# Attention and an eight-expert layer in one kernel: sixteen gather buffers, scatters in a row, counts by TensorE, and value jobs moved into attention

## The edit

- `NZ`, the buffers of gathered tiles, goes from 10 to 16. GpSimd gathers tiles 8 to 13 after the last attention step (before: 8 and 9), tiles 14 and 15 behind the first two result scatters, and from result 7 on one tile for each result, nine tiles ahead (before: eight).
- The last batch's eight scatters stand behind the results of tiles 5, 6 and 7 as 4, 3 and 1 (before: 3, 3 and 2 behind 6, 7 and 8, with gathers between them).
- The running token counts of the tiles of a batch are no longer summed by VectorE one tile after another: TensorE adds them in PSUM with four more matmuls; VectorE keeps one sum for each batch.
- Value jobs 2 to 7 (batches 1 to 3), and the split of their inputs into high and low parts, move from the prologue into attention steps 3, 5, 6, 7, 8, 9 and 0 to 2. The sum with the projection bias on GpSimd moves into steps 0 to 3.
- The weights come in four pieces instead of two on each queue. The bias product of the queries, 32 small instructions at the end of the prologue (16 matmuls of one column), becomes 16 matmuls between the weight products, a copy, a transpose and a copy.
- The concatenated outputs of attention keep one batch (`sa`) instead of all.

```diff
@@ -23,11 +23,11 @@
 KF = NK - LEVELS[-2]
-V_ALL_AT = 2 * TB * N + 2 * (JT + 1) * P + 4 * JT + 4 * JT + 3 * N // 2 + N + 8 * JT + H + NT * H
+VC = H * DH + H
+V_ALL_AT = 2 * TB * N + 2 * (JT + 1) * P + 4 * JT + 4 * JT + 3 * N // 2 + N + 8 * JT + H + NT * H + 2 * VC
...
-NZ = 10
-VC = H * DH + H
+NZ = 16
...
@@ -65,6 +65,8 @@
 B1_AT = 22
+X_AT = {b - 1: b for b in range(1, B)}
+V_AT = {3: 2, 5: 3, 6: 4, 7: 5, 8: 6, 9: 7}
...
@@ -307,14 +314,15 @@
         J_B, J_V = H // 2, H // 2 + 1
-        JOBS = J_V + NT // 2
-        V_BANKS = (3, 4, 5, 7)
-        X_SPLIT = (5, 6, 7, 8)
+        PRODUCT_BANKS = (0, 1, 2, 3, 4, 5, 6, 0)
+        MISC_BANK, T_BIAS_BANK = 1, 2
+        V_BANKS = (3, 4)
+        X_SPLIT = 4
...
-            return min(n + 1, J_V)
+            return n + 1
...
@@ -331,8 +339,9 @@
                     (6, "y"): ["R5"], (7, "h"): ["R6"], (7, "y"): ["count"], (8, "h"): ["experts"], (8, "y"): ["slots"]}
-        TILE_POOL = {0: ["V"], 6: [0, 1, 2], 7: [3, 4, 5], 8: [6, 7], 11: ["F"]}
-        TILE_FETCH = {t: [t + 8] for t in range(2, 8)} | {8: [16], 9: [17], 10: [18], 11: [19]} | {t: [t + 8] for t in range(12, NK - 8)}
+        TILE_POOL = {0: ["V"], 5: [0, 1, 2, 3], 6: [4, 5, 6], 7: [7], 10: ["F"]}
+        EARLY_FETCH = range(LEVELS[0], LEVELS[1] - 2)
+        TILE_FETCH = {t: [LEVELS[1] - 2 + t] for t in range(2)} | {t: [t + 9] for t in range(LEVELS[1] - 9, NK - 9)}
...
@@ -350,8 +359,8 @@
             sp.dma_start(cols[:], columns).then_inc(s_cols_in, 16)
-            for i in range(2):
-                sp.dma_start(wkT[:, 8 * i:8 * i + 8, :], wkT_in[:, 8 * i:8 * i + 8, :]).then_inc(s_w_in[i], 16)
+            for i in range(4):
+                sp.dma_start(wkT[:, 4 * i:4 * i + 4, :], wkT_in[:, 4 * i:4 * i + 4, :]).then_inc(s_w_in[i], 16)
...
@@ -523,12 +532,19 @@
-            pool.wait_ge(s_x_in, 16)
-            pool.wait_ge(s_rows_in, 16)
-            for b in range(B):
+            def add_projection_bias(b):
+                if b == 0:
+                    pool.wait_ge(s_x_in, 16)
+                    pool.wait_ge(s_rows_in, 16)
...
+
+            link(pool.memset(bq_at[:], 0.0))
+            pool.wait_ge(s_cols_in, 16)
+            for i in range(4):
+                ins = pool.tensor_copy(bq_at[:, 4 * i:4 * i + 4, i], cols[:, C_BQ + 4 * i:C_BQ + 4 * i + 4])
+            ins.then_inc(s_bq, 1)
...
@@ -545,13 +561,15 @@
                     fetch_tile(FETCH_AT[k])
+                if k in X_AT or k == B - 1:
+                    add_projection_bias(k)
...
-            for t in range(LEVELS[0], NZ):
+            for t in EARLY_FETCH:
...
@@ -570,26 +588,32 @@
         def _(act):
-            for i in range(2):
-                act.dma_start(wqT[:, 8 * i:8 * i + 8, :], wqT_in[:, 8 * i:8 * i + 8, :]).then_inc(s_w_in[i], 16)
+            for i in range(4):
+                act.dma_start(wqT[:, 4 * i:4 * i + 4, :], wqT_in[:, 4 * i:4 * i + 4, :]).then_inc(s_w_in[i], 16)
...
-            for n in range(J_V):
+            def x_hi(b):
+                act.wait_ge(s_xT_in[b], 16)
+                act.activation(xt[0][:, b * N:(b + 1) * N], x_T[:, b * N:(b + 1) * N], ACT.Copy).then_inc(s_xhi, 1)
+
+            for n in range(J_B):
...
-                bk = banks[n % 8]
-                if n < J_B:
-                    act.activation(m_all[:, 2 * n:2 * n + 2, 0, :], bk.rearrange("p (a n) -> p a n", a=2)[:, :, 0:D], ACT.Copy).then_inc(s_sact, 1)
-                else:
-                    act.activation(t_bias[:], bk[:, 0:H], ACT.Copy).then_inc(s_sact, 1)
-                if n in X_SPLIT:
-                    b = X_SPLIT.index(n)
-                    act.wait_ge(s_xT_in[b], 16)
-                    act.activation(xt[0][:, b * N:(b + 1) * N], x_T[:, b * N:(b + 1) * N], ACT.Copy).then_inc(s_xhi, 1)
+                bk = banks[PRODUCT_BANKS[n]]
+                act.activation(m_all[:, 2 * n:2 * n + 2, 0, :], bk.rearrange("p (a n) -> p a n", a=2)[:, :, 0:D], ACT.Copy).then_inc(s_sact, 1)
+                if n == X_SPLIT:
+                    x_hi(0)
+            act.wait_ge(s_tb_ps, 1)
+            act.activation(bq_rows[:], banks[7][:, 0:D], ACT.Copy).then_inc(s_tb_rows, 1)
+            act.wait_ge(s_tb_T, 1)
+            by_head = banks[T_BIAS_BANK][:, 0:P].rearrange("p (a i) -> p i a", a=4)[:, 0:4, :]
+            act.activation(t_bias[:].rearrange("p (i a) -> p i a", a=4), by_head, ACT.Copy).then_inc(s_tb, 1)
...
+                if g == 0:
+                    act.wait_ge(s_tb, 1)
...
@@ -669,6 +693,8 @@
                     save_t_hi(k + 2)
+                if k in X_AT:
+                    x_hi(X_AT[k])
...
@@ -775,49 +803,50 @@
             dve.tensor_copy(rlb_b[:], cols[:, C_RLB:C_RLB + 1].to_broadcast([P, P])).then_inc(s_rw, 1)
-            for n in range(JOBS):
+            def x_lo(b):
+                dve.wait_ge(s_xhi, b + 1)
+                dve.tensor_tensor(xt[1][:, b * N:(b + 1) * N], x_T[:, b * N:(b + 1) * N], xt[0][:, b * N:(b + 1) * N].bitcast(f32),
+                                  ALU.subtract).then_inc(s_xlo, 1)
+
+            def values_of_two_tiles(i, bk):
+                dve.wait_ge(s_fill, J_V + i + 1)
+                v = bk.rearrange("p (a n) -> p a n", a=2)
+                for hh in range(2):
+                    heads = slice(8 * DH * hh, 8 * DH * hh + 8 * DH)
+                    by_head = [w.rearrange("p a (h e) -> p a h e", h=8) for w in
+                               (v[:, :, heads], row_bias[:, R_BV:R_BV + H * DH][:, heads].unsqueeze(1).to_broadcast([P, 2, 8 * DH]))]
+                    dve.tensor_tensor(v_all[:, 8 * hh:8 * hh + 8, 2 * i:2 * i + 2, VW * hh:VW * hh + DH].rearrange("p h a e -> p a h e"),
+                                      *by_head, ALU.add)
+                dve.tensor_tensor(c_s[:, 2 * i:2 * i + 2, :], v[:, :, H * DH:VC],
+                                  c_bias[:].unsqueeze(1).to_broadcast([P, 2, H]), ALU.add).then_inc(s_sdve, 1)
+
+            for n in range(J_B):
...
-                bk = banks[n % 8 if n < J_V else V_BANKS[(n - J_V) % 4]]
-                v = bk.rearrange("p (a n) -> p a n", a=2)
-                if n < J_B:
-                    dve.wait_ge(s_sact, act_done(n))
-                    ins = dve.tensor_copy(vc32[:, H * DH + 2 * n:H * DH + 2 * n + 2], v[:, :, D])
-                    if n == J_B - 1:
-                        dve.wait_ge(s_wv_in, 16)
-                        link(ins)
-                        dve.tensor_copy(vc[0][:], vc32[:]).then_inc(s_vchi, 1)
-                        dve.wait_ge(s_vchi, 1)
-                        dve.tensor_tensor(vc[1][:], vc32[:], vc[0][:].bitcast(f32), ALU.subtract).then_inc(s_vcw, 1)
-                    dve.tensor_tensor(m_all[:, 2 * n:2 * n + 2, 1, :], v[:, :, 0:D],
-                                      m_all[:, 2 * n:2 * n + 2, 0, :].bitcast(f32), ALU.subtract).then_inc(s_sdve, 1)
-                elif n == J_B:
-                    dve.wait_ge(s_sact, act_done(n))
-                    dve.wait_ge(s_rows_in, 16)
-                    dve.tensor_tensor(rbias[:], bk[:, 2 * H:2 * H + E], row_bias[:, R_RB:R_RB + E], ALU.add)
-                    dve.tensor_copy(c_bias[:], bk[:, H:2 * H]).then_inc(s_sdve, 1)
-                    dve.wait_ge(s_sdve, dve_done(n))
-                    dve.wait_ge(s_vzero, 1)
-                else:
-                    i = n - J_V
-                    for hh in range(2):
-                        heads = slice(8 * DH * hh, 8 * DH * hh + 8 * DH)
-                        by_head = [w.rearrange("p a (h e) -> p a h e", h=8) for w in
-                                   (v[:, :, heads], row_bias[:, R_BV:R_BV + H * DH][:, heads].unsqueeze(1).to_broadcast([P, 2, 8 * DH]))]
-                        dve.tensor_tensor(v_all[:, 8 * hh:8 * hh + 8, 2 * i:2 * i + 2, VW * hh:VW * hh + DH].rearrange("p h a e -> p a h e"),
-                                          *by_head, ALU.add)
-                    dve.tensor_tensor(c_s[:, 2 * i:2 * i + 2, :], v[:, :, H * DH:VC],
-                                      c_bias[:].unsqueeze(1).to_broadcast([P, 2, H]), ALU.add).then_inc(s_sdve, 1)
-                    if i == 1:
-                        save_t_lo(0)
-                    elif i == 3:
-                        save_t_lo(1)
-                    elif i == 4:
-                        row_maxima(0)
-                if n in X_SPLIT:
-                    b = X_SPLIT.index(n)
-                    dve.wait_ge(s_xhi, b + 1)
-                    dve.tensor_tensor(xt[1][:, b * N:(b + 1) * N], x_T[:, b * N:(b + 1) * N], xt[0][:, b * N:(b + 1) * N].bitcast(f32),
-                                      ALU.subtract).then_inc(s_xlo, 1)
+                v = banks[PRODUCT_BANKS[n]].rearrange("p (a n) -> p a n", a=2)
+                dve.wait_ge(s_sact, act_done(n))
+                ins = dve.tensor_copy(vc32[:, H * DH + 2 * n:H * DH + 2 * n + 2], v[:, :, D])
+                if n == J_B - 1:
+                    dve.wait_ge(s_wv_in, 16)
+                    link(ins)
```

(144 more changed lines are left out.)

## The computation

```python
x = L0_attn_x                                     # [4, 512, 128]: B batches, N tokens, D
y = einsum('bnd,hde->bhne', x, Wkqv) + bkqv       # 16 heads; k, q of 128, v of 8
A = softmax(mask(q @ k.T / sqrt(128)))            # causal
sa = einsum('bhnm,bhmd->bnhd', A, v).reshape(4, 512, 128)
x = layernorm(x + sa @ Wp + bp)
# ffn on the 2048 tokens, 8 experts, 2 of them for each token
logits = ln(x, router_ln) @ router_w.T + router_b
topw, topi = top_k(softmax(logits), 2); topw /= topw.sum()
ys = [gelu(ln(x, ls_e) @ W1_e.T + B1_e) @ W2_e.T + B2_e for e in experts]
x = layernorm(x + sum_e gates[t, e] * ys[e][t])
```

## The kernel as it stood

| | before |
|---|---|
| median of three runs | 491.61 us |
| the profiled execution | 491.16 us, span 489.0 us |
| busy in the span: TensorE, VectorE, GpSimd | 86%, 61%, 64% |
| 338 to 386 us (48 us): TensorE, GpSimd busy | 35.86 us, 28.05 us |
| 386 to 458 us (72 us): TensorE, GpSimd busy | 67.33 us, 50.35 us |
| granted clock of TensorE, 15 to 20, 20 to 25, 25 to 30 us | 0.87, 0.50, 0.95 |
| granted clock of TensorE, 378 to 382, 382 to 386 us | 0.81, 0.50 |

### Its profile

The page is one execution under the profiler, slowest core; times in us unless marked ns, Lnnn a source line. Parts: engine busy times, 40 slices in busy tenths (PEclk is TensorE's granted clock), DMA queues, the critical chain, the costliest instruction groups (busy, mean ns, idle before and its releaser), DMA issues.

```text
span 489.0 us, 9140 instructions
## 1 busy us (share of the span) xinstructions
PE 421.7 (86%) x2797; PEld 345.3 (71%) x2797; DVE 299.8 (61%) x1063; ACT 221.2 (45%) x401; POOL 313.4 (64%) x576
## 2 busy tenths in 40 slices
PE   3999989989999999999999999899975799999200
PEld 3988767868786787787777877776764677777200
DVE  7775768566677664657984756983685243444071
ACT  2326545545365454474544464454443154444222
POOL 3446585674774777674678889686557677775231
PEclk9799999999999999999999999999999599999755
DMA  8800264473800000000001011120011111111142
GB/s 289 270 1 2 63 231 170 146 265 125 246 3 0 14 18 11 7 2 1 7 13 65 12 56 26 46 71 27 24 39 51 43 45 55 50 55 40 52 163 64
DMA packets 25645, 35.09 MB, mean 72 GB/s; under 512 B 2944, under 2 KB 15648, under 8 KB 25600
## 3 DMA queue, kind: packets, MB, share of 16 engines
q1 hardware_dynamic: 20736, 25.13, 15.6%
q0 software_dynamic: 3520, 7.29, 4.9%
q10 hardware_dynamic: 1344, 2.10, 1.2%
HBM read 18.64 MB, written 15.87 MB: 71 GB/s over the span
## 4 chain that ended last, share of the span: by engine, by line
PE 62%; POOL 11%; DVE 10%; issue 8%; DMA 5%; ACT 3%; POOLq 0%; DVEq 0%; SPq 0%; ACTq 0%
PE ps_o L1147 7%; PE ps_sT L1134 6%; PE ps_sT L1093 6%; PE ps_sT L1092 6%; PE ps_sT L1311 6%; PE ps_sT L1091 6%; PE ps_rows L1109 5%; PE ps_t L1091 3%; POOL slots L504 3%; PE ps_t L1092 2%; PE ps_t L1093 2%; DVE row_scratch L753 2%; POOL diag L471 2%; PE ps_rows L1321 2%; POOL p L454 2%
## 5 line engine op out<-in xcount | busy, mean ns | idle before, releaser
L753 DVE CUSTOM_DVE_ANT_0 row_scratch<-ps_rows,causal_row 128x256 bf16<-128x256 f32 (+3 forms) x256 | 110.3, 487 | 58.4 <-PE ps_rows L1109 57.8
L599 ACT ACTIVATE p<-ps_sT,p_bias 128x512 f32<-128x512 f32 x64 | 44.0, 687 | 109.1 <-PE ps_sT L1134 109.1
L454 POOL TENSOR_SCALAR_AFFINE_SELECT p<-p 128x256 f32<-128x256 f32 x128 | 50.1, 417 | 52.0 <-ACT p L600 51.6
L1093 PE MATMUL ps_sT<-t_hi,xt_lo 128*128 128x512 f32 (+3 forms) x256 | 82.6, 323 | 0.0
L1092 PE MATMUL ps_sT<-t_lo,xt_hi 128*128 128x512 f32 (+3 forms) x256 | 82.3, 322 | 0.0
L1091 PE MATMUL ps_sT<-t_hi,xt_hi 128*128 128x512 f32 (+3 forms) x256 | 81.0, 317 | 0.4 <-ACT p L599 0.4
L1134 PE MATMUL ps_sT<-diag,onesr 128*128 128x512 f32 (+1 forms) x192 | 72.7, 379 | 4.9 <-POOL diag L472 4.9
L471 POOL TENSOR_TENSOR diag<-ident,shift 128x512 fp32r<-128x512 f32 x64 | 66.7, 1041 | 5.0
L744 DVE SCALAR_TENSOR_TENSOR t_lo<-ps_t,t_bias,t_hi 128x512 fp32r<-128x512 f32 x64 | 47.9, 748 | 31.9 <-ACT t_hi L593 31.9
L593 ACT ACTIVATE t_hi<-ps_t,t_bias 128x512 fp32r<-128x512 f32 x64 | 44.1, 689 | 44.8 <-PE ps_t L1093 44.8
L600 ACT ACTIVATE p<-ps_sT,p_bias 128x768 f32<-128x768 f32 x64 | 57.3, 895 | 0.0
(11 more groups left out here) (241 smaller groups left out, 782.6 us busy)
## 6 DMA issues: line engine op xcount, KB each, us to landing
slots<-z_lo SPq DMA_DIRECT2D x8, 1040.0 KB
w_raw<-in_w1T SPq DMA_DIRECT2D x8, 256.0 KB, 2.8
w_rows<-in_w SPq DMA_DIRECT2D x8, 256.0 KB, 3.1
w_s<-in_w2T SPq DMA_DIRECT2D x8, 256.0 KB, 5.3
b_b<-hidden_biases SPq DMA_DIRECT2D x4, 512.0 KB, 3.8
slots<-z_hi SPq DMA_DIRECT2D x8, 195.0 KB
wkT<-in_wkT SPq DMA_DIRECT2D x2, 516.0 KB, 7.3
wqT<-in_wqT ACTq DMA_DIRECT2D x2, 512.0 KB, 6.0
```

The lines of the kernel that those rows point to most:

```text
L454: ins = pool.affine_select(out=view, in_=view, compare_op=ALU.is_ge, fill=0.0, base=0, pattern=[[0, 2], [1, P]], channel_multiplier=-1)
L753: ins = dve.tensor_tensor_reduce(row_scratch[:, bk, at:at + n], ps_rows[:, bk, at:at + n], causal_row[:, N - n:N], 1.0, 2 * MASKED, ALU.ad ...
L1093: return pe.matmul(dst, lhs[1], rhs[0], start=False, stop=stop)
```

## Measured

Run time went down by 2.7%.

The changed kernel takes 479.24 us (median of four runs, 478.39 to 480.56). The kernel before takes 491.94 us (median of four, 490.70 to 497.04). The ratio is 0.9725, 95% interval 0.9653 to 0.9797: 2.7% faster, 12.7 us by the medians. The profiled spans are 489.0 us before and 477.2 us after, 11.8 us apart.

What follows compares the result with a forecast made beforehand. Two stretches were taken to matter: the prologue, and the expert tiles after attention, where GpSimd issues all gathers and scatters in one queue. Sum: 491.6 - 10 (tiles) - 1 (prologue, net) = 480.5 us, range 475 to 486.

Steps and rivals of the forecast that it cites:

- 10 us on the expert tiles: Expert tiles after attention: 13 us gained by tile 20, about 3 taken back for GpSimd, 10 us net.
- 1 us on everything else: Prologue and attention: earlier start less the jobs' return and VectorE's share, net about -1 us; counting tokens small.
- Gathers in GpSimd's idle time, scatters in a row: After attention: six gathers fill 4.67 us of idle time, ten issues take 12.6 us, tile 16 lands near 381 us.
- About 5 us less: Expert tiles, at tile 16: TensorE still stops, but about 5 us less.
- The 13 us up to tile 20: Expert tiles: lead of nine tiles keeps tile 20 on time, at 391.4 us against 404.4, 13 us gained.
- GpSimd's pace among the tiles: Expert tiles: about 3 us taken back from the gain for GpSimd's pace and its norm work.
- Attention starts 7 to 8 us earlier: Prologue: six value jobs moved out are 7.6 us; finer weight loads and overlapped bias products add a little.
- The jobs cost 4.5 us inside attention and VectorE adds 2: Attention: returning value jobs cost some 4.5 us at full clock; VectorE's share lengthens steps 5 to 9 by another 2.
- Counts on TensorE "small": Token counts: counting them on TensorE was called small, with no size of its own in the sum.

## Afterwards

### Why the time came out as forecast, though its two halves did not

480.5 us was forecast and 479.24 measured, but the forecast put 10 us on the expert tiles and 1 us on everything else. The traces show 5.4 us on the tiles and 6.2 us by the end of attention. Two errors of opposite sign cancelled, so the number was right by luck.

**The main cause.** There are two, of like size. First, attention starts 6.4 us earlier (first exponential at 26.54 instead of 32.97 us) by a shorter prologue, of which its first steps give 2.4 us back: with the weights loaded in two pieces again instead of four the kernel took 482.27 us instead of 479.24, with the bias product of the queries alone in its old form, 16 matmuls of one column in a row, 482.84, and with the whole old prologue 487.21. Second, the gathers no longer stand between the last batch's scatters: with the old gather order alone the kernel took 484.83 us. The token counts on TensorE are the third part: with them back on VectorE it took 481.26 us. Put back one at a time, gather order, counts, weight pieces and bias product cost 5.6 + 2.0 + 3.0 + 3.6 = 14.2 us by the medians, and with the whole prologue in place of the last two 15.6; the whole change was 12.7. The runs of these kernels spread by 1 to 3 us (4.5 for the whole prologue), and the changed kernel was not run again beside them, so the parts are known to about 1 or 2 us each.

**Gathers in GpSimd's idle time, scatters in a row: right in mechanism.** Ten issues of 1.26 us from the moment the last batch's slot numbers are known, then 2.4 us of landing and the gather, were to bring tile 16 at about 381 us without any gain ahead of it. In the changed kernel that gather was issued at 372.67 us, and attention had ended 6.2 us earlier; TensorE's transpose of that tile starts as soon as it lands, at 375.26 us. Put back by 6.2 us, tile 16 lands at 381.4, 0.4 us from the forecast. (The row of 2.60 us of the kernel before already runs from the start of the issue to the landing.) "About 5 us less" of TensorE's stop came out as 4.2.

**The 13 us up to tile 20: the step that failed.** The prediction read the wait of 3.78 us, after which a tile landed at 404.42 us, as tile 20, and so expected 13 us by tile 20, nearly 8 of them behind tile 16. Counted by its gathers, tile 20 of the kernel before landed at 397.97 us; put back by the same 6.2 us it lands at 393.2 in the changed kernel, 4.8 us earlier. Counted by the GELUs of the kernel before, tiles 13 to 18 followed each other every 2.55 us, and only tile 19 took 3.55 us; the late tile was tile 22, which is transposed three tiles ahead, and it cost 1.0 us. The 3.78 us run from the issue of a transfer to its landing, with TensorE working for most of them; the windows of TensorE in the kernel before (columns: stretch, its length, busy time of PE, PEld, DVE, ACT and POOL, granted clock, DMA share, GB/s) had said so:

```profile
398.00:402.00 4.00, 3.98 (x26) 3.09 (x25) 1.52 (x5) 2.62 (x7) 3.02 (x4) 1.00 0.16 49
402.00:406.00 4.00, 2.93 (x20) 2.33 (x20) 1.61 (x5) 1.68 (x5) 3.09 (x4) 1.00 0.19 56
```

What the new order really took away is the stop ahead of tile 12, 4.24 us. In the kernel before it was caused by tile 15's gather, which stood behind six scatters; the timeline of TensorE shows the wait for it:

```profile
379.40 0.33 PE L1249 MATMUL ps_t<-ident,z_in 128*128 128x128 f32 x1 [3.08 <-DMA z_in<-slots,tile_slots]
```

The stop came back (6.91 us between two tiles) as soon as the old order was put back. The term was sized 10 us; the trace gives 5.4 and the run alone 5.6.

**GpSimd's pace among the tiles: too much set aside.** 3 us were set aside; tiles 13 to 18 lost 0.45 us. 7.64 us still pass from tile 12 to tile 13, because tile 16 waits for the scatters to land.

**Attention starts 7 to 8 us earlier: right in size, wrong in reason.** The first diagonal matmul moved from 31.12 to 23.64 us, 7.5 us. The prediction laid this on the six value jobs, 7.6 us at 0.21 us for a matmul. With the jobs back in the prologue the kernel took 478.60 us with them behind the first row scores and 479.25 us in their old place, against 479.24 without: moving them brought nothing that can be told from nothing. Attention started 0.3 and 1.4 us later, and steps 1 to 9 gave 2.7 and 2.55 us back. These two traces had no stretch at 1.2 GHz there and the changed kernel had 3.4 us; half of that, 1.7 us, is an estimate of what it cost, and at an equal clock the move would be worth -0.7 and +0.6 us. The 0.21 us are the price at half the clock; with the other parts of the change in place the same matmuls take 0.11 us there, and part of them fills waits. The real reasons are the first weights, which landed 1.9 us earlier, and the bias product, with a stretch at 1.2 GHz of 3.4 us instead of 6.8.

A page of the Trainium skill bears on the weights. The Trainium skill, Perfetto Trace Analysis, section DMA Optimizations, says that splitting transfers into smaller ones may let some start sooner, and that where the DMA engines are generally idle the whole may then be done sooner. Here it paid though they were saturated (share 1.04 to 1.06 from 5 to 20 us in the changed kernel): what counted was when the first four heads were complete, not the throughput.

**The jobs cost 4.5 us inside attention and VectorE adds 2: the first right in five of six steps, the second did not come.** Steps 3, 5, 6, 7 and 9 (each from the exponential before to its own) grew by 0.65 to 0.70 us, as six matmuls of 0.11 us should make them. VectorE never became the bound: TensorE was busy 43.00 of the 43 us from 33 to 76 us in the changed kernel. And step 8 shrank by 0.93 us. In the kernel before, GpSimd waited for a weight load ahead of it:

```profile
61.25 1.29 POOL L442 TENSOR_TENSOR w_rows<-w_rows,bias_rows_of_experts 128x512 f32<-128x512 f32 x1 [2.31 <-DMA w_rows<-in_w]
```

GpSimd was done with this 0.3 us behind the exponential of step 7 (62.54 and 62.24 us), and TensorE then waited 1.4 us for the diagonal of step 8. In the changed kernel GpSimd waits for the same load, but is done 0.6 us ahead of that exponential (57.89 and 58.53), and TensorE does not wait. That the longer steps ahead of it make the difference is a reading of the traces; with the jobs back in the prologue step 8 took 5.37 and 5.49 us again, against 4.61. Together the jobs cost 2.44 us up to step 9 instead of 6.5.

**Counts on TensorE "small": wrong.** They are worth 2.0 us by the run with them put back, 1.65 us of it in three attention steps.

### What to carry to other kernels

A row of a chain of waits that names a transfer gives the time from its issue to its landing, not the stop of the engine that needs it: count the tiles between two such rows and read the engine's busy time in that stretch before giving it a price. A price taken from a stretch at half the clock is not that of the work; ask what the clock will be where the work is moved or left. Work taken out of a prologue pays only what it costs more there than in its new place: here six jobs saved 0.3 to 1.4 us at the start (2.0 to 3.1 at an equal clock, by the estimate above) and cost 2.55 to 2.7 us in the steps. The first piece of the first load, and chains of tiny operations on the bound path, paid more.

### What the runs showed of the hardware

TensorE's clock fell in the prologue of six of the nine kernels, in three of them while TensorE was busy without a pause. Lengths at 1.2 GHz between 14 and 28 us, from the granted clock in the profiled executions:

```text
bias product as 16 one-column matmuls in a row    before 6.8, with the whole prologue back 10.2, with this form alone back 10.2
bias product between the weight products          changed 3.4, gather order back 3.4, counts back 3.4,
                                                  value jobs back 0 and 0, weights in two pieces 0
```

In the three kernels with the old form, TensorE runs 32 small instructions with their weight loads in a row for 3.5 to 4.0 us, and is busy 2.00 of 2.00 us in 14 to 16 us. The clock falls 1.4 us behind the end of that row in the kernel before, 1.1 us behind it with this form alone back, and within it (2.8 of 4.0 us) with the whole prologue back. In the changed kernel TensorE had stood still for 1.7 of the 8 us from 16 to 24 us before and while it fell. The Trainium skill, TensorE: Matmul & The Clock Gate, section "What's actually happening", says that the clock follows how busy TensorE has been; the busy share of the profile does not show that here: at 4.00 of 4.00 us busy from 16 to 20 us the clock was 1.00 in one kernel (the value jobs back behind the first row scores) and 0.69 and 0.55 in two others (the whole prologue back, the old bias product back). That the old form of the bias product brings the longer stretch is supported by three kernels against six, one of the three differing from the changed kernel in that form alone; with one profile for each kernel it is not proved, and what in the form does it was not varied. How much of the 3.6 us of the bias product is the clock stays open; its own length is 0.55 us, and the first exponential came 1.9 us later.

The clock also goes with the spread of the runs. Of the kernel before, seven runs at a mean granted clock of 0.952 or more took 489.87 to 493.90 us, and seven at 0.941 to 0.945 took 494.13 to 497.32. So a difference of 2 or 3 us between two kernels is to be read beside the clock of both.
